# Expert weights spread by a DRAM broadcast, running sum on VectorE, first biases ahead of the modulation

### What is the reference?

```python
sa, ca, ga, sb, cb, gb = split(silu(c) @ wmod)           # modulation; ga, gb bounded away from 0
h = layernorm(x) * (1 + ca) + sa
x = x + ga * causal_attention(h)                         # 16 heads of 8
h = layernorm(x) * (1 + cb) + sb
# the block under gb:
r = h + attention(layernorm(h) * g1 + b1_) @ w_o + b_o   # not causal, 16 heads of 8
h3 = layernorm(r) * g2 + b2_
logits = h3 @ gate_w + gate_b
topv, topi = top_k(logits, 2)
ew = sum(one_hot(topi, 8) * softmax(topv)[..., None], axis=1)      # 256 x 8
hid = relu(einsum('td,edf->etf', h3, W1) + b1)                     # 8 experts, 128 -> 512
out_e = einsum('etf,efd->etd', hid, W2) + b2                       # 512 -> 128
moe = einsum('etd,te->td', out_e, ew)
out = x + gb * (r + moe)
```

### What was edited?

At the start, the two bias matmuls of the first attention layer move ahead of the condition's matmuls. The value projection becomes a slot of the attention order; the four modulation matmuls become one with 512 columns; the product of probabilities and values waits head by head rather than for a group. The slot tables and the filler counts are new. In the expert stage TensorE spreads only the weights of experts 0 and 1. Those of 2 to 7 are stored to DRAM as soon as they are known and loaded back as a broadcast to all partitions, in pairs with the two experts interleaved, so that VectorE reads them at a stride of 2. The running sum moves from GpSimd to VectorE. The experts' second biases are gated by GpSimd early on and multiplied straight into the output banks, which the last products then add to.

```diff
-CLOCK = (27, 1, 9, 1, 54, 9, 4, 20, 10)
-PE_HOLD = ({2: 7, 3: 7, 5: 3, 42: 2, 48: 11},
-           {2: 12, 5: 2, 15: 10, 30: 4, 39: 2, 44: 9})
-TAIL = ((10, 3), (11, 4))
...
+CLOCK = (13, 3, 9, 1, 56, 7, 12, 14, 16)
+PE_HOLD = ({0: 5, 2: 6, 6: 7, 40: 1, 42: 2, 48: 7},
+           {3: 5, 6: 2, 16: 10, 30: 6, 45: 8})
+TAIL = ((5, 0), (16, 0))
...
+PE_V_PROJ = ({2: 0},
+             {2: 0})
...
-PE_MOD = ({20: 0, 21: 1, 25: 2, 26: 3},
+CLOCK = (13, 3, 9, 1, 56, 7, 12, 14, 16)
...
+PE_MOD = ({21: 0},
           {})
...
-        expert_rows = sb("expert_rows", [2 * E, E, P], F32R)
+        expert_rows = sb("expert_rows", [2 * E, 2, P], F32R)
...
+        ew_pairs = ew_bc[:, :, :].rearrange("p (m e) t -> p m (e t)", e=2).rearrange("p m (t e) -> p m t e", e=2)
+        ew_rows = nc.dram_tensor("ew_rows", (E // 2 - 1, T, 2), F32, kind="Internal").ap()
...
+            sp.wait_ge(ew_step, EW_STEPS)
+            for t in range(NT):
+                sp.dma_start(ew_rows[:, P * t:P * (t + 1), :].rearrange("m p e -> p m e"),
+                             ew[:, t, 2:E].rearrange("p (m e) -> p m e", e=2)).then_inc(ew_stored, 16)
+            sp.wait_ge(ew_stored, 16 * NT)
+            for n, pairs in enumerate((slice(0, 1), slice(1, E // 2 - 1))):
+                sp.dma_start(ew_pairs[:, pairs.start + 1:pairs.stop + 1, :, :].rearrange("p m t e -> p (m t e)"),
+                             ew_rows[pairs].rearrange("m t e -> (m t e)")[None, :].to_broadcast([P, 2 * T * (pairs.stop - pairs.start)])
+                             ).then_inc(ew_pairs_in[n], 16)
...
-            def accumulate(e):
-
-                pool.wait_ge(weighted_done, e + 1)
-                if e > 1:
-                    pool.wait_ge(acc_done, e - 1)
-                pool.tensor_tensor(moe[:, :], weighted[:, 0, :] if e == 1 else moe[:, :], weighted[:, e, :], ALU.add).then_inc(acc_done, 1)
...
+            pool.tensor_tensor(b2_rows[:, :], b2_rows[:, :], mod[0:2 * E, GB, :], ALU.mult).then_inc(b2_gated, 1)
...
-            for e in range(1, E - 2):
-                accumulate(e)
-            pool.wait_ge(b2_done, 1)
-            pool.wait_ge(acc_done, E - 3)
-            pool.tensor_tensor(moe_b2[:, :], moe[:, :], b2_sum[:, :], ALU.add).then_inc(moe_b2_done, 1)
...
-                if 3 <= e < 3 + E // 2:
-
-                    m = e - 3
-                    act.wait_ge(ew_bc_full, m + 1)
-                    act.activation(ew_bc[:, 2 * m:2 * m + 2, :], turn_bank[:, :].rearrange("p (e t) -> p e t", e=2),
-                                   ACT.Copy).then_inc(ew_bc_done, 1)
-            act.wait_ge(b2_full, 1)
-            act.activation(b2_sum[:, :], turn_bank[:, 0:T], ACT.Copy).then_inc(b2_done, 1)
+                if e == 3:
+                    act.wait_ge(ew_bc_full, 1)
+                    act.activation(ew_bc[:, 0:2, :], turn_bank[:, :].rearrange("p (e t) -> p e t", e=2), ACT.Copy).then_inc(ew_bc_done, 1)
...
             def weigh(e):
                 dve.wait_ge(down_full, e + 1)
-                dve.wait_ge(ew_bc_done, e // 2 + 1)
+                if e < 2:
+                    dve.wait_ge(ew_bc_done, 1)
+                    of_e = ew_bc[:, e, :]
+                else:
+                    dve.wait_ge(ew_pairs_in[min(e // 2, 2) - 1], 16)
+                    of_e = ew_pairs[:, e // 2, :, e % 2]
                 for q in (slice(0, P), slice(P, T)) if e == E - 1 else (slice(0, T),):
-                    dve.tensor_tensor(weighted[:, e, q], down_bank[e % DOWN][:, q], ew_bc[:, e, q], ALU.mult).then_inc(weighted_done, 1)
+                    dve.tensor_tensor(weighted[:, e, q], down_bank[e % DOWN][:, q], of_e[:, q], ALU.mult).then_inc(weighted_done, 1)
+                if 1 <= e < E - 1:
+                    dve.wait_ge(weighted_done, e + 1)
+                    if e > 1:
+                        dve.wait_ge(acc_done, e - 1)
+                    dve.tensor_tensor(moe[:, :], weighted[:, 0, :] if e == 1 else moe[:, :], weighted[:, e, :], ALU.add).then_inc(acc_done, 1)
 
...
-            dve.wait_ge(moe_b2_done, 1)
-            dve.wait_ge(weighted_done, E - 1)
-            dve.tensor_tensor(moe_b2[:, :], moe_b2[:, :], weighted[:, E - 2, :], ALU.add).then_inc(moe_b2_done, 1)
...
+            def first_biases(L):
+
+                if L == 0:
+                    pe.wait_ge(cols_in, 16)
+                    pe.wait_ge(pool_setup, 2)
+                else:
+                    pe.wait_ge(cols_free, HEADS)
+                for a, bias in (("q", BQ1), ("k", BK1)):
+                    pe.matmul(first_bank[a][:, 0:T], ident[:, :], cols[:, bias + L:bias + L + 1].to_broadcast([P, T]),
+                              start=True, stop=True)
+
             pe.wait_ge(warm_zeroed, 1)
             keep_clock(CLOCK[0])
+            first_biases(0)
+            keep_clock(CLOCK[1])
             pe.wait_ge(silu_done, 1)
...
             def project_v(L):
+                if L == 0:
+                    pe.wait_ge(mod_cols_done, 2)
...
-                if L == 0 and GH * g < POOL_MASKED:
-                    pe.wait_ge(masked, (GH * g + GH) // 2)
-                else:
-                    pe.wait_ge(cols_free, L * HEADS + GH * g + GH)
...
+                    if L == 0 and n < POOL_MASKED:
+                        pe.wait_ge(masked, n // 2 + 1)
+                    else:
+                        pe.wait_ge(cols_free, L * HEADS + n + 1)
...
-            def modulation(m):
-
-                if m == 0:
-                    pe.wait_ge(silu_done, 2)
-                    pe.wait_ge(wmod_in[1], 16)
-                    pe.wait_ge(v_done, 1)
-                ins = pe.matmul(av_bank[:, C * m:C * (m + 1)], silu_bc[:, :], wmod[:, C * (2 + m):C * (3 + m)], start=True, stop=True)
-                if m == 3:
-                    ins.then_inc(mod_full, 1)
+            def modulation():
+
+                pe.wait_ge(silu_done, 2)
+                pe.wait_ge(wmod_in[1], 16)
+                pe.wait_ge(v_done, 1)
+                pe.matmul(av_bank[:, :], silu_bc[:, :], wmod[:, 2 * C:6 * C], start=True, stop=True).then_inc(mod_full, 1)
...
-                project_v(L)
                 keep_clock(CLOCK[3 + 3 * L])
                 stacks = 1
                 for slot in range(PE_SLOTS[L]):
                     hold_clock(L, PE_HOLD[L].get(slot, 0), stacks)
-                    if slot in PE_ROWS[L]:
+                    if slot in PE_V_PROJ[L]:
+                        project_v(L)
+                    elif slot in PE_ROWS[L]:
...
-                pe.wait_ge(ew_bc_done, E // 2)
-                pe.matmul(turn_bank[:, 0:T], b2_rows[:, :], ewT[:, :].bitcast(F32), start=True, stop=True).then_inc(b2_full, 1)
-
-            def spread_weights(m):
+                pe.wait_ge(b2_gated, 1)
+                pe.wait_ge(ew_bc_done, 1)
+                pe.wait_ge(hid_done, (E - 1) * NJ + 1)
+                for t in range(NT):
+                    pe.matmul(out_bank[t][:, 0:C], ewT[:, P * t:P * (t + 1)].bitcast(F32), b2_rows[:, :], start=True, stop=True)
+
+            def spread_weights():
 
                 pe.wait_ge(ewT_done, 1)
-                if m == 0:
-                    pe.wait_ge(consts, CONSTS)
-                if m:
-                    pe.wait_ge(ew_bc_done, m)
+                pe.wait_ge(consts, CONSTS)
                 for n in range(2):
-                    ins = pe.matmul(turn_bank[:, T * n:T * (n + 1)], expert_rows[:, 2 * m + n, :], ewT[:, :], start=True, stop=True)
+                    ins = pe.matmul(turn_bank[:, T * n:T * (n + 1)], expert_rows[:, n, :], ewT[:, :], start=True, stop=True)
                 ins.then_inc(ew_bc_full, 1)
 
             first_up()
             for e in range(1, E):
                 up(e)
-                if 3 <= e < 3 + E // 2:
-                    spread_weights(e - 3)
-                if e == E - 1:
-                    second_biases()
+                if e == 3:
+                    spread_weights()
                 down(e - 1)
                 if e == 1:
 
                     pe.wait_ge(ew_step, 1)
                 if e == 2:
                     turn_weights()
+            second_biases()
             down(E - 1)
 
 
             pe.wait_ge(diag_done, 1)
 
-            pe.wait_ge(moe_b2_done, 2)
-            for n, part in enumerate((moe_b2, weighted[:, E - 1, :])):
+            pe.wait_ge(acc_done, E - 2)
+            for n, part in enumerate((moe, weighted[:, E - 1, :])):
                 for t in range(NT):
                     if n == 1:
                         pe.wait_ge(weighted_done, E + t)
-                    ins = pe.matmul(out_bank[t][:, 0:C], part[:, P * t:P * (t + 1)], gate_diag[:, :], start=(n == 0), stop=(n == 1))
+                    ins = pe.matmul(out_bank[t][:, 0:C], part[:, P * t:P * (t + 1)], gate_diag[:, :], start=False, stop=True,
+                                    skip_group_check=True)
                     if n == 1:
                         ins.then_inc(out_full, 1)
```

### What does the profiler show before the change?

How to read it: one execution, slowest core, us unless ns; L and a number is a source line. 1 busy time by engine, 2 the same in 40 slices (tenths; PEclk the granted TensorE clock), 3 DMA queues, 4 the chain that set the end, 5 groups by cost and what they waited for, 6 DMA issues and landing times.

```text
span 108.1 us, 2073 instructions; the slowest of 8 cores (105.8 to 108.1 us)
## 1 busy us (share of the span) xinstructions
PE 100.9 (93%) x727; PEld 73.4 (68%) x727; DVE 63.2 (59%) x183; ACT 59.4 (55%) x144; POOL 53.8 (50%) x63
## 2 busy tenths in 40 slices
PE   6699999999999799999999999887999999999991
PEld 2277667767676475575766765363879989899880
DVE  5801876754630629379886462225399866677571
ACT  5803512647765313561484987424696879777700
POOL 6470299942222430699999999980500002420410
PEclk9999999999999999999999999999999999999999
DMA  2999983350000000002450000000000000000001
GB/s 64 164 222 222 328 288 97 141 194 3 0 0 9 0 0 0 3 0 24 170 185 15 0 0 6 0 0 0 0 0 0 9 0 0 0 3 0 0 0 49
DMA packets 3338, 5.93 MB, mean 55 GB/s; under 512 B 624, under 2 KB 2176, under 8 KB 3328
## 3 DMA queue, kind: packets, MB, share of 16 engines
q1 hardware_dynamic: 3040, 5.72, 18.7%
q10 hardware_dynamic: 288, 0.09, 0.3%
HBM read 5.68 MB, written 0.13 MB: 54 GB/s over the span
## 4 chain that ended last, share of the span: by engine, by line
PE 84%; DVE 8%; ACT 3%; issue 2%; DVEq 0%; ACTq 0%
PE bank L1158 11%; PE bank L1113 10%; PE bank L866 9%; PE bank L1012 7%; PE bank L950 4%; PE bank L969 4%; PE bank L920 3%; PE bank L953 3%; PE bank L988 3%; PE bank L894 2%; PE bank L949 2%; PE bank L985 2%; PE bank L964 2%; PE bank L903 2%; PE bank L1024 2%
## 5 line engine op out<-in xcount | busy, mean ns | idle before, releaser
L497 ACT ACTIVATE probs<-bank 128x384 f32<-128x384 f32 (+1 forms) x32 | 16.5, 542 | 6.4 <-PE bank L986 4.7
L866 PE MATMUL bank<-warm 128*128 128x512 bf16 (+3 forms) x67 | 18.6, 388 | 1.2 <-DVE warm L602 1.1
L340 POOL TENSOR_TENSOR W_low<-W,W_high 128x1024 fp32r<-128x1024 f32 x8 | 18.9, 2360 | 0.6
L337 POOL TENSOR_TENSOR W_high<-W,one 128x1024 fp32r<-128x1024 f32 x8 | 15.2, 1894 | 5.4 <-DMA W<-in_experts 5.4
L571 ACT ACTIVATE probs<-bank,cols 128x256 f32<-128x256 f32 x32 | 13.3, 467 | 4.8 <-PE bank L1113 4.8
L805 DVE TENSOR_TENSOR k_stack<-probs,q_stack 128x512 fp32r<-128x512 f32 x16 | 11.7, 737 | 5.6 <-ACT q_stack L578 5.3
L701 DVE TENSOR_REDUCE peak<-bank 128x2 f32<-128x512 f32 x16 | 10.5, 690 | 3.9 <-PE bank L954 3.3
L866 PEld LDWEIGHTS bank<-warm 128*128 128x128 bf16 x67 | 6.5, 105 | 7.2 <-issue 1.7
L1158 PE MATMUL bank<-q_stack,W_high 128*128 128x256 f32 x32 | 9.8, 308 | 0.1
L1113 PE MATMUL bank<-h_high,W_high 128*128 128x256 f32 x32 | 9.3, 293 | 0.0
L1158 PE MATMUL bank<-q_stack,W_low 128*128 128x256 f32 x32 | 9.0, 282 | 0.0
(11 more groups left out here) (198 smaller groups left out, 245.3 us busy)
## 6 DMA issues: line engine op xcount, KB each, us to landing
W<-in_experts SPq DMA_DIRECT2D x8, 512.0 KB, 5.1
ew_bc<-in_w_first SPq DMA_DIRECT2D x2, 128.0 KB, 4.5
wmod<-in_L_wmod SPq DMA_DIRECT2D x1, 256.0 KB, 4.7
w_in<-in_w_in SPq DMA_DIRECT2D x1, 192.0 KB, 3.8
w_in<-in_L_ffn_w_qkv SPq DMA_DIRECT2D x1, 192.0 KB, 5.5
rows_bc<-in_rows SPq DMA_DIRECT2D x1, 132.0 KB, 4.0
x_in<-in_x SPq DMA_DIRECT2D x1, 128.0 KB, 2.3
wmod<-in_L_wmod SPq DMA_DIRECT2D x1, 128.0 KB, 3.7
```

The costliest lines, as they stand in the source:

```text
L337: pool.tensor_tensor(W_parts[0][:, e, :], W[:, e % W_RING, :], one[:, 0:1].to_broadcast([P, WIDE]), ALU.mult).then_inc(w_high, 1)
L340: pool.tensor_tensor(W_parts[1][:, e, :], W[:, e % W_RING, :], W_parts[0][:, e, :], ALU.subtract).then_inc(w_low, 1)
L497: act.activation(p[:, 0:width], col_bank[n % 2][:, 0:width], ACT.Exp, scale=SCALE).then_inc(cols_free, 1)
L866: pe.matmul(ps[:, 0:P * m], warm[:, :], warm[:, None, :].to_broadcast([P, m, P]), start=True, stop=True)
```

### How fast was the old version?

| | |
|---|---|
| median of 3 runs | 110.53 us |
| the profiled execution | 110.3 us |
| its span, slowest core (all cores) | 108.1 us (105.8 to 108.1) |
| busy: PE, DVE, ACT, POOL | 100.9, 63.2, 59.4, 53.8 us |
| share of the chain of waits: PE, DVE, ACT, issue | 84%, 8%, 3%, 2% |
| granted TensorE clock, all cores | 0.999 to 1.000 |

### What did the forecast say?

TensorE was taken to bound the start, through its chain of waits, and the gapless expert stage. Gains of 1.4 + 1.3 + 0.4 = 3.1 us led from about 110.3 to 107.2 us; predicted 107.3 us, range 105.9 to 109.0 us.

### Faster or slower?

Slower: a run takes 2.4% more time than it did.

The changed kernel took 112.93 us (median of 5 runs, 111.81 to 113.39), the kernel before 110.19 us beside it. The ratio is 1.0237, with a 95% interval of 1.0197 to 1.0277: slower by 2.4%, clear of noise, though the interval does not clear 2.0%. Ratios leave out executions over 1.5% above the quickest of their kernel; all five of the changed kernel count. The profiled one (111.81 us) is the quickest of the five. Forecast were 107.3 us and a range of 105.9 to 109.0 us.

What follows compares the result with a forecast made beforehand.

Steps and rivals of the forecast that it cites:

- The broadcast lands by about 91 us, with 2 us per store and 3 to 5 us per load, ahead of a first use near 92 us: Expert stage: the weights' trip through DRAM begins near 84.2 us and lands by about 91 us, just before use near 92.
- A landing 3 us or more late ends at about 111.5 us, and slower by over 2% has a chance of 0.04: Expert stage: a late broadcast holds VectorE at the third weighting, starves TensorE once; about 111.5 us; slower: chance 0.04.
- The early biases are worth 1.4 us: Start: bias matmuls fill 3.1 to 4.85 us, ahead of the condition's; 1.71 us come off, less queueing: about 1.4 us.
- Three spreads are worth 1.3 us: Expert stage, TensorE busy without a gap: three of four spreads go, 0.43 us each, together 1.3 us.
- VectorE has room for the sums: Expert stage: six additions of about 0.43 us fit into VectorE's idle 1.1 to 1.3 us per expert.
- The new attention order is worth 0.4 us: Attention stages: changed order, fewer fillers and the moved value projection gain 0.4 us, as most fillers lie in remaining waits.

### Why was the prediction wrong?

The change made the kernel slower by 2.4% where a gain of 3 us was forecast. The main cause is the store to DRAM, which stands ahead of the broadcast load: with the same loads but without that store the kernel took 107.98 us, against 112.93 us with it, 4.95 us less. The store and load made the weights of the third expert available at 94.7 us on the slowest core; VectorE stood for 3.96 us, TensorE was idle for 3.06 us, and behind that its clock fell.

- *The broadcast lands by about 91 us, with 2 us per store and 3 to 5 us per load, ahead of a first use near 92 us.* This step failed. The forecast gave the trip 6.8 us, from 84.2 to 91 us. On the slowest core it took 12.5 us, although it began earlier: from 82.2 us, when the first store was issued, to 94.7 us. And VectorE was ready for the weights at 90.7 us. Both stores, in 8-byte pieces, took 5.2 to 7.2 us until the load could be issued, and from there it was another 5.3 to 6.3 us to the first use. The nearest row of the kernel before is the 64 KB output store (1.6 us, in rows of 512 bytes), and it is no measure for a store of 3 KB in 384 pieces. With rows of 24 bytes the leg of the two stores took 3.4 to 4.9 us, and three of six executions of the kernel took 0.982 of the time before, the other three about the same time as before: the layout of the store, and not its bytes, had been left out. The Trainium skill, "DMA: Bandwidth & Descriptors", section "Specifications", says that a transfer under 512 bytes makes the engine read, modify and write. Pieces of 8 and of 24 bytes both lie below it, so that rule doesn't tell them apart. The same page, section "Anatomy of one DMA — SWDGE (gpsimd) path", has a fixed cost of some 2 us for a transfer that GpSimd issues, mostly the wait until the target confirms the last byte. None here is issued by GpSimd: the output store's 1.6 us is near that figure, the second small store's 4.2 us (24-byte rows) and 6.3 us (8-byte pieces), issued by SyncE, are not, and the measurement decides.
- *A landing 3 us or more late ends at about 111.5 us, and slower by over 2% has a chance of 0.04.* By the forecast's own numbers (91 for 92 us) two DMAs in a row had 1 us of slack, so the chance was too small. The way to end slower was named rightly, a late landing, VectorE in front of the third weighting and TensorE starved once; what was left out is the clock. Behind the idle stretch TensorE's granted clock was 0.50 from 97 to 103 us, and 7.1 us of products took 9.4 us.
- *The early biases are worth 1.4 us.* Mis-sized. With TensorE spreading all weights again and the rest of the change in place, the kernel was at 0.9947 (0.9920 to 0.9975) of before, about 0.6 us. The rows show two reasons. The 1.71 us came from the slowest core, where TensorE was at half pace at that point; on three of eight cores the same matmuls took half of that. And their input landed between 3.06 and 3.81 us, not by 3.1 us on every core, so that the condition's matmuls began at 5.25 to 6.00 us for 4.82 to 5.16 us. Between the slowest cores the expert stage began 0.45 us earlier, and 0.5 to 1.2 us over all profiled executions of the changed kernel and its variants.
- *Three spreads are worth 1.3 us.* Right in kind, and somewhat more: 1.7 us between the kernel in which TensorE spreads all weights (109.71 us) and the one whose loads start without a store (107.98 us).
- *VectorE has room for the sums.* Right as long as the weights are there: with TensorE spreading all weights, TensorE was busy without a gap (8.90 of 8.90 us) while VectorE made the sums. Once the weights were late, two of the sums, 0.8 us, stood between their landing and TensorE's next product.
- *The new attention order is worth 0.4 us.* Not shown; it was not run alone, and the 0.6 us above holds it too.

That the clock's fall costs time of its own is shown by the cores of one execution: from the first use of the loaded weights to the last results, the six cores whose clock fell took 11.7 to 12.8 us, the two at 1.00 took 10.5 us, and with fillers that held the clock all eight took 10.5 us. That the idle stretch sets the fall off fits this: with fillers in it the clock was 0.995 to 1.000 in that execution, though in another it was 0.983 and 0.984 on two cores. But the kernel with fillers still took 113.30 us, as the weights then came about 1.1 us later and the output's store was slow on two cores. How much of the 2.4% is clock is therefore open. An estimate from the changed kernel's profiled execution: with 10.5 us everywhere its slowest core would span 108.6 us for 110.1 us, so 1.5 us there.

### What carries over to other kernels?

A round trip through DRAM is two DMAs in a row, here 11.1 to 13.5 us from the first store's issue to the first use, and it replaces three spreads worth 1.7 us: count from when the data are known to when they are used, and take each leg's price from a row with pieces of the same size. Lay such a store out so that each partition writes one contiguous row; going from three pieces of 8 bytes to one of 24 took 2 us off. Count what an idle TensorE does to the clock: here 1.2 to 2.3 us on top of the wait. Before a stage's gain is read from the slowest core, look at the same rows on the fastest: here half of a term of 1.7 us was that core's pace.

### What did the hardware show that was not expected?

The DMA engines were idle for most of the store leg (stretch, length, PE, PEld, DVE, ACT, POOL, clock, DMA share, GB/s), on the changed kernel's slowest core:

```profile
82.20:84.50 2.30, 2.30 (x22) 2.30 (x21) 1.98 (x6) 1.87 (x6) 0.00 (x0) 1.00 0.29 13
84.50:89.00 4.50, 4.50 (x37) 4.23 (x36) 3.05 (x7) 3.62 (x9) 0.00 (x0) 1.00 0.00 0
```

The pieces went out by 84.5 us, and the load was issued at 89.0 us: 4.5 us passed with almost no packets. Nor does a small store take long by itself. With 24-byte rows the two stores landed like this on the slowest core (the first in 1.7 us, the second in 4.2 us; they count on one semaphore, and the first is taken as landed when it reached 16):

```profile
DMA to landing us min/median/max: 1.7/3.0/4.2
```

Over both profiled executions with 24-byte rows, the first store took 1.4 to 1.9 us on every core, like the 64 KB output store, and the second, issued 0.4 us behind it, 3.0 to 4.5 us. One store of all 256 tokens in place of two was not run; by these rows it is the next thing to try.

At the start, the same four matmuls took 1.03 us on one core and 1.91 us on another while the granted clock was given as 1.00 on both: for the first microseconds the durations tell the pace, the clock row does not. And an idle stretch's length alone did not tell whether the clock would fall: in the changed kernel it fell on a core that was idle for 1.64 us (core 7, mean 0.982) and not on cores idle for 2.75 and 2.99 us (cores 3 and 4, 1.000). The Trainium skill, "TensorE: Matmul & The Clock Gate", section "Part 1: The HAM clock gate (the "warmup" mystery)", says that the throttled state is the default and activity releases it; the fall to 0.50 and the return to 1.00 under steady work agree with that.
